# Two-layer local attention after a state-space block, on eight cores: first keys and queries transposed before the next h, and the last tiles' residual sums and h transpositions moved

**Profiler page.** The page is one execution under the profiler, slowest core; times in us unless marked ns, Lnnn a source line. Parts: engine busy times, 40 slices in busy tenths (PEclk is TensorE's granted clock), DMA queues, the critical chain, the costliest instruction groups (busy, mean ns, idle before and its releaser), DMA issues.

```text
span 382.5 us, 6668 instructions; the slowest of 8 cores (378.1 to 382.5 us)
## 1 busy us (share of the span) xinstructions
PE 335.2 (88%) x2382; PEld 273.2 (71%) x2382; DVE 281.1 (74%) x815; ACT 227.3 (59%) x505; POOL 169.8 (44%) x159
## 2 busy tenths in 40 slices
PE   7797878799999999979797898997999997989982
PEld 4485746678777868758576698895787886679871
DVE  3664877988976948878697658866797797756674
ACT  0584767767462238777796664245888886553330
POOL 2203544553664956285956022125738768002120
PEclk9987999989999999999999999998999999899995
DMA  7900005000600000000001700060000000000001
GB/s 173 324 18 0 1 30 191 1 2 0 233 0 3 3 0 0 2 0 3 2 18 41 266 15 2 2 232 0 0 3 3 1 2 21 3 2 14 2 0 69
DMA packets 4902, 16.02 MB, mean 42 GB/s; under 512 B 646, under 2 KB 2054, under 8 KB 4358
## 3 DMA queue, kind: packets, MB, share of 16 engines
q1 hardware_dynamic: 4870, 15.60, 12.2%
HBM read 14.29 MB, written 0.66 MB: 39 GB/s over the span
## 4 chain that ended last, share of the span: by engine, by line
PE 42%; DVE 30%; ACT 11%; issue 8%; POOL 7%; DMA 2%; POOLq 0%; SPq 0%; DVEq 0%; ACTq 0%
PE psum L399 7%; PE psum L401 5%; PE psum L400 5%; DVE Pm L1627 5%; DVE cacc L943 5%; PE psum L1453 5%; POOL rnk L1722 3%; PE psum L1422 2%; PE psum L451 2%; PE psum L583 2%; POOL rk L1726 2%; DMA stage<-w_in 2%; PE psum L1435 2%; DVE gg L1957 2%; ACT ggT_hi L1928 2%
## 5 line engine op out<-in xcount | busy, mean ns | idle before, releaser
L1523 ACT ACTIVATE Pm<-Pm,nb,s8q 128x256 f32<-128x256 f32 x80 | 47.1, 590 | 16.9 <-DVE nb L1632 16.8
L399 PE MATMUL psum<-hnT_hi,w_hi 128*128 128x384 f32 (+3 forms) x88 | 28.4, 322 | 5.2 <-DVE hnT_lo L1839 5.2
L1710 POOL TENSOR_TENSOR t<-t 128x512 f32<-128x512 f32 x10 | 13.0, 1298 | 38.0 <-DVE t L1360 38.0
L1928 ACT ACTIVATE ggT_hi<-gg 128x384 fp32r<-128x384 f32 (+3 forms) x24 | 11.3, 472 | 30.6 <-DVE gg L1957 30.6
L943 DVE SCALAR_TENSOR_TENSOR cacc<-convx,msm,cacc 128x256 f32<-128x256 f32 x36 | 26.2, 730 | 4.0 <-ACT cacc L689 3.1
L1627 DVE CUSTOM_DVE_ANT_0 Pm<-psum,mask_sets 128x256 f32<-128x256 f32 x80 | 29.1, 420 | 0.0
L399 PE MATMUL psum<-wqkv_hi,hT_hi 128*128 128x512 f32 x64 | 27.4, 428 | 0.0
L400 PE MATMUL psum<-hnT_lo,w_hi 128*128 128x384 f32 (+3 forms) x88 | 27.2, 309 | 0.0
L401 PE MATMUL psum<-hnT_hi,w_lo 128*128 128x384 f32 (+3 forms) x88 | 27.1, 308 | 0.0
L451 PE MATMUL psum<-idle_data,ones 128*64 128x256 f32 x92 | 24.1, 416 | 2.5 <-DVE ones L1084 2.2
L401 PE MATMUL psum<-wqkv_hi,hT_lo 128*128 128x512 f32 x64 | 25.7, 401 | 0.0
(11 more groups left out here) (252 smaller groups left out, 1132.6 us busy)
## 6 DMA issues: line engine op xcount, KB each, us to landing
stage<-wqkv SPq DMA_DIRECT2D x2, 1536.0 KB, 8.3
stage<-w SPq DMA_DIRECT2D x2, 1386.0 KB, 8.4
tab<-rot SPq DMA_DIRECT2D x2, 768.0 KB, 11.5
stage<-w SPq DMA_DIRECT2D x2, 768.0 KB, 9.9
stage<-w_in SPq DMA_DIRECT2D x2, 612.0 KB, 7.7
xin<-x_in SPq DMA_DIRECT2D x4, 256.0 KB, 10.9
stage<-wo SPq DMA_DIRECT2D x2, 512.0 KB, 9.2
stage<-w_out SPq DMA_DIRECT2D x1, 512.0 KB, 10.9
```

The source lines that it names most:

```text
L399: pe.matmul(dst, hi_w, hi_x, start=start, stop=False, skip_group_check=True)
L1523: last = act.activation(Pm[:, at, :, :], Pm[:, at, :, :], ACT.Exp, bias=nb[:, head:head + 1], scale=s8q[:, head:head + 1], accum_out=rs[:, ...
L1710: gp.tensor_tensor(t1[:, 1, :] if into is None else into[:], t1[:, 1, :], t2[:, 1, :], ALU.add).then_inc(a_ksum, 1)
L1928: act.activation(ggT_hi[0:w, c, 0:tokens(b)], gg[c % 2][0:w, 0:tokens(b)], ACT.Copy).then_inc(f_gghi, 1)
```

**Old kernel.**

- time, median of 3 runs: 384.4 us (383.96 to 385.71)
- the profiled execution: 384.24 us
- its span on the slowest core: 382.5 us (cores: 378.1 to 382.5)
- TensorE busy: 335.2 us, 88%
- VectorE busy: 281.1 us, 74%
- ScalarE busy: 227.3 us, 59%
- GpSimd busy: 169.8 us, 44%
- chain that ended last, by engine: TensorE 42%, VectorE 30%, ScalarE 11%, GpSimd 7%, issue 8%, DMA 2%

**Task.**

```python
x = x + _layernorm(_L0_attn_ref(_layernorm(x), ...))   # state-space block (mamba), 8 heads
x = x + _layernorm(_L0_ffn_ref(_layernorm(x), ...))    # two layers of what follows

h = shift_token(x)                  # second half of the features from the token before
q, k, v = split(h @ wqkv, 3)        # 8 heads of 64
q = l2norm(q) * qs;  k = l2norm(k) * ksc
q, k = rotary_xpos(q, k)
o = local_attention(q, k, v)        # windows of 128: own tile and the one before, scale 8
x = x + o @ wo
h = layernorm(shift_token(x)) * lg + lb
a, g = split(h @ w1 + b1, 2)
x = x + (a * gelu(g)) @ w2 + b2
```

**Change tried.** Ahead of step 3, TensorE no longer transposes h of tile 4 between keys and queries: `transpose_k` and `transpose_q` of tile 3 follow each other, and five calls of `keep_busy` instead of ten stand behind them. ScalarE copies values, keys and queries before `tail_x(2)`. The h of tile 4 is transposed in step 3, between the two score halves, which now stand in a row with nothing else between; the first key projection comes after both. ScalarE makes its high half ahead of the first exponentials, VectorE its low half between the two maxima, and the key rotation follows the second maxima. In steps 4 and 5 of layer 0 (`late_x`), `tail_sum` goes from ahead of the key rotation to behind the query rotation, and the h transposition, its high half and its low half each go behind the other work of the step's end: behind the second `weigh_v`, behind `spread`, behind `normalise`. The arithmetic is the same.

```diff
--- before.py
+++ after.py
@@ -664,13 +664,9 @@
             within(i)
             project_out(pe, i - 1)
             project_v(pe, 0, Q0)
-            keep_busy(pe, 2, 4)
             transpose_k(pe, 0, Q0)
-            keep_busy(pe, 2, 3)
-            pe.wait_ge(m_X, 2)
-            transpose_h(pe, 0, Q0 + 1, bank=6, keys_out=KV0)
             transpose_q(pe, 0, Q0)
-            keep_busy(pe, 2, 3)
+            keep_busy(pe, 2, 5)
 
         def mamba_scalar(act):
             def normed(g):
@@ -809,11 +805,10 @@
             squares(act, 0, Q0, 0)
             values(act, 0, KV0)
             keys_hi(act, 0, KV0, bank=6)
-            tail_x(act, 2)
             values(act, 0, Q0)
             keys_hi(act, 0, Q0)
-            shifted_hi(act, 0, Q0 + 1, bank=6)
             queries_hi(act, 0, Q0)
+            tail_x(act, 2)
 
         def statistics(ve, tiles, buffers, bn, mv, var, count, at=slice(0, MT)):
             st6, mv_sb, var_sb, _ = buffers
@@ -1140,7 +1135,6 @@
             residual(ve, i - 1)
             keys_lo(ve, 0, KV0, bank=6)
             keys_lo(ve, 0, Q0)
-            shifted_lo(ve, 0, Q0 + 1, bank=6)
             queries_lo(ve, 0, Q0)
 
         def power(gp, dst, src, signal, t=slice(0, MT)):
@@ -1457,10 +1451,17 @@
 
             def step(i):
                 first, last = i == Q0, i == TILES - 1
+                late_x = l == 0 and Q0 < i < Q0 + 3
                 scores(i, 0)
-                if not last:
+                if l == 0 and first:
+                    pe.wait_ge(m_X, 2)
+                    transpose_h(pe, 0, Q0 + 1, keys_out=Q0)
+                    scores(i, 1)
                     project_k(pe, l, i + 1)
-                scores(i, 1)
+                else:
+                    if not last:
+                        project_k(pe, l, i + 1)
+                    scores(i, 1)
                 if l == 0 and first:
                     gated_transpose(pe, TILES - 1)
                 if not last:
@@ -1482,15 +1483,16 @@
                 weigh_v(i, 0)
                 if not last:
                     transpose_q(pe, l, i + 1)
-                if i + 2 < TILES:
+                if i + 2 < TILES and not late_x:
                     transpose_h(pe, l, i + 2, keys_out=i + 1)
                 spread_sums(pe, l, i)
                 weigh_v(i, 1)
+                if late_x:
+                    transpose_h(pe, l, i + 2, keys_out=i + 1)
 
             if l == 0:
                 pe.wait_ge(m_y, ONE + TILES - NSTATE)
                 pe.wait_ge(m_r, ONE + TILES - NSTATE - 1)
-                pe.wait_ge(a_hT_lo, Q0 + 1 - KV0 + 1)
             else:
                 transpose_k(pe, l, Q0)
                 transpose_q(pe, l, Q0)
@@ -1560,6 +1562,8 @@
                     outputs(i - 1)
                 if Q0 < i < Q0 + 4:
                     ffn_weights_hi(i - Q0 - 1)
+                if l == 0 and first:
+                    shifted_hi(act, 0, Q0 + 1)
                 exps(i, 0)
                 if not last:
                     squares(act, l, i + 1, 1)
@@ -1578,9 +1582,12 @@
                     queries_hi(act, l, i + 1)
                 if l == 0 and Q0 < i < Q0 + 3:
                     tail_x(act, i - Q0 + 2)
-                if i + 2 < TILES:
+                    spread(i)
                     shifted_hi(act, l, i + 2)
-                spread(i)
+                else:
+                    if i + 2 < TILES:
+                        shifted_hi(act, l, i + 2)
+                    spread(i)
                 if l == LAYERS - 1:
                     if first:
                         act.activation(shifts[:, KV0:TILES], shifts[:, KV0:TILES], ACT.Copy, scale=-1.0).then_inc(m_norm, 1)
@@ -1655,14 +1662,18 @@
 
             def step(i):
                 first, last = i == Q0, i == TILES - 1
+                late_x = l == 0 and Q0 < i < Q0 + 3
                 maxima(i, 0)
                 if not first:
                     outputs(i - 1)
-                if l == 0 and Q0 < i < Q0 + 3:
-                    tail_sum(ve, i - Q0 + 2)
-                if not last:
+                if l == 0 and first:
+                    shifted_lo(ve, 0, Q0 + 1)
+                    maxima(i, 1)
                     rotate(ve, l, i + 1, 1)
-                maxima(i, 1)
+                else:
+                    if not last:
+                        rotate(ve, l, i + 1, 1)
+                    maxima(i, 1)
                 if last:
                     group_statistics(ve, l * FG, 0)
                     group_normalise(ve, l * FG, 0)
@@ -1671,11 +1682,13 @@
                     if l == 0 and first:
                         gated_lo(ve, TILES - 1)
                     rotate(ve, l, i + 1, 0)
+                if late_x:
+                    tail_sum(ve, i - Q0 + 2)
                 if not first:
                     attention_residual(ve, l, i - 1)
                 elif l == 0:
                     residual(ve, TILES - 1)
-                if l == 0 and Q0 < i < Q0 + 3:
+                if late_x:
                     tail_x1_statistics(ve, i - Q0 + 2)
                 probs(i, 0)
                 if not last:
@@ -1688,9 +1701,11 @@
                 else:
                     group_scaled(ve, l * FG)
                     group_low(ve, l * FG, 0)
-                if i + 2 < TILES:
+                if i + 2 < TILES and not late_x:
                     shifted_lo(ve, l, i + 2)
                 normalise(i)
+                if late_x:
+                    shifted_lo(ve, l, i + 2)
                 if l == 0 and i < Q0 + 2:
                     tail_statistics(ve, i - Q0 + 3)
```

**Effect.** New time over old: 0.9846, so faster.

The changed kernel took **378.62 us** in the median of five runs (378.13 to 378.95, and one of 399.34 in which the clock of one die was disturbed and which the comparison leaves out); the kernel before 384.5. The ratio is 0.9846, 95% interval 0.9812 to 0.9881. The profiled execution took 378.13 us. Predicted were 378.5, range 376.2 to 381.5.

A forecast was written before the change was run, and what follows sets the result against it. It took the slowest core's chain to be bound by fill and short transpositions ahead of the first scores, then TensorE's waits for X in steps 4 and 5. 384.24 - 1.9 - 1.85 - 1.95 = 378.5 us, range 376.2 to 381.5.

The forecast's parts named there:

- Part 1: Up to the first scores of step 3: half the fill and the h transposition gone, scores 3.0 us earlier.
- Part 2: Step 3: the h chain now runs between the score halves, so 1.9 of the 3.0 us are left.
- Part 3: Steps 4 and 5: sum moved and h transposed late, saving 1.85 us in step 4 and 1.95 in step 5.
- The 0.4 of the sum: Steps 4 and 5: taking the line 882 sum from ahead of the key rotation brings the rotation forward 0.40 us.
- rival B: Steps 4 and 5: only the sum's 0.4 us each, X or late h still gating; 381.5 us, chance 0.06.
- Sum: Whole kernel: savings of 1.9, 1.85 and 1.95 us, the whole 5.7 arriving at the end; 378.5 us.
- the late core keeps its lateness: All cores: savings must come on every core, and the slowest, core 4, stays late; cores differ by 4.4 us.
- Rival A: Step 3: the handover gives nothing, h so late that the key rotation ends as before; 380.4 us, chance 0.08.
- D: Step 3 keeps 3.0 us, ScalarE's wait hidden, and low-clock stretches leave the slowest core; 376.6 us, chance 0.05.
- Rival C: Half the fill gone, TensorE at 1.2 GHz from first scores through step 3, some 12 us; 386.9 us, chance 0.06.
- the 0.7 us of idle time: Step 3: TensorE idles some 0.7 us ahead of the key projection, waiting for h's low half; clock stays 1.00.

The follow-up runs named there:

- experiment 1: The changed kernel with its handover alone, steps 4 and 5 put back as in the kernel before: 383.32 us, ratio 0.9965.
- experiment 2: The kernel before with only the edits of steps 4 and 5: 380.48 us, ratio 0.9876.
- experiment 3: The changed kernel with the h of steps 4 and 5 transposed at its old place, the tail's sum still moved: 382.4 us, ratio 0.9918.
- experiment 4: The changed kernel with the tail's sum back ahead of the key rotation in steps 4 and 5, h still late: 380.89 us, ratio 0.9878.
- experiment 5: The changed kernel without its five fill calls ahead of the first scores: 380.68 us, ratio 0.9896.
- experiment 6: The changed kernel with key projection and key rotation back between the two score halves of step 3: 379.5 us, ratio 0.9858.
- experiment 7: The kernel of experiment 6 with three fill calls in TensorE's wait for the low half of h: 380.84 us, ratio 0.9887.
- experiment 8: The changed kernel with h transposed last in every step of both layers that transposes one: 378.83 us, ratio 0.9845.
- experiment 9: The changed kernel with the first h ahead of both score halves, key projection and rotation between them, three fill calls: 378.47 us, ratio 0.9828.

**Why the prediction was right, and where its terms were off.**

- **Part 1**, 3.0 us at the scores: 3.38 by the biases. The mechanism is as told (fill in one block, then scores at once). The advance was sized too small: from the keys' transposition to the scores it was 134.68 - 131.29 = 3.39 us, where I had 1.32 + 2.4 = 3.72. I had added durations, and a row's duration reaches into the next row's start: the two transpositions of 0.60 and 0.66 took the queue 1.09, the fill of 2.37 took it 2.30.
- **Part 2**, 1.9 us left, so 1.1 given back: 1.10 given back, 2.28 left. The chain came as worked out: hT_lo right behind the first maxima, TensorE's idle stretch 0.88 us (said 0.7), ScalarE's wait 0.99 (said a microsecond).
- **Part 3**, 1.85 and 1.95 us: 1.84 and 1.93. The 0.4 of the sum measured 0.39 by itself, so rival B's "0.4 each" is just what the kernel without the late h does. Missed: the 0.15 us of step 6, where `nb` now falls into a piece of GpSimd's work; I followed step 5 only up to the next maxima.
- **Sum**: 5.7 said, 5.90 by the yardstick; +0.38 on part 1 and -0.18 in the rest. That all of it would arrive at the end did not hold core by core: the mean core is 4.9 us earlier, as more cores meet the low clock behind the steps. The time came out near the forecast because the slowest core of the changed kernel is not as late ahead of the change as the one of before was (128.2 against 130.0 us in the profiled executions). To that extent 378.5 against 378.6 is luck. The prediction's "the late core keeps its lateness" failed too: core 4 was the slowest, and core 2 is now.
- **Rival A** is refuted by experiment 1, **B** by the profile and experiments 2 to 4. **D**'s 3.0 us for part 2 did not come. Its other half did in step 4, where no core falls any more, but over the mean of the cores the later falls cost more than that saves.
- **Rival C** named the right danger and the wrong size. The granted clock stayed 1.00 in step 3, but not by itself: taking the five calls away, or letting TensorE wait 1.79 and not 0.88 us for hT_lo, brings it down (experiments 5 and 6). The score halves in a row are worth 0.83 us by their order, and beside that they fill the wait. The prediction said of the 0.7 us of idle time that step 3 stays nearly as busy; that was true for this order of the halves and false for the other, and the prediction had put no value on the order. The rule of the Trainium skill that it weighed ("TensorE: Matmul & The Clock Gate", Part 1: The HAM clock gate), that the throttled clock is the default and activity releases it, agrees with experiments 5 to 7 in direction. The price of such a fall in step 3 was 0.5 to 2.0 us on a core.

**What to carry to other kernels.**

A transposition that needs a late tile belongs behind the work that needs nothing of it: 1.45 us a step here, and nothing at all in the steps where the tile is in time (experiment 8). Where work is moved into a handover, follow the first product through all its stages in series: 1.1 of 3.4 us came back there, and putting the long series first (experiment 9) won 0.8 of that again. Before fill is removed or a wait lengthened, check the granted clock on every core, since some cores fall and others don't in the same execution. And judge an edit of a microsecond between two instructions of one core, then by the mean of the cores, and only last by the slowest core, which adds up every fall it met.

**What the runs showed of the hardware.**

**Falls of the clock outside the change decide the spread of one version.** Beside step 3 every version shows short stretches at the lower clock, in the first 100 us and near 200, 258, 319 and 365 us, on some cores and not on others. The same program, the late h without the moved sum (experiment 4), by core:

```profile
core 0: 371.2 us, clock 0.983
...
core 4: 379.1 us, clock 0.957
```

Windows of core 0:

```profile
10.00:40.00 30.00, 23.25 (x147) 17.31 (x145) 19.70 (x68) 20.53 (x47) 5.77 (x11) 1.00 0.32 107
...
197.00:207.00 10.00, 8.13 (x58) 5.91 (x60) 8.70 (x40) 6.49 (x19) 1.95 (x2) 1.00 0.76 288
...
254.00:264.00 10.00, 8.11 (x57) 6.55 (x58) 8.06 (x30) 6.32 (x20) 4.63 (x5) 1.00 0.00 0
```

and of core 4:

```profile
10.00:40.00 30.00, 23.76 (x122) 18.08 (x120) 17.52 (x63) 18.65 (x42) 5.91 (x10) 0.83 0.33 108
...
197.00:207.00 10.00, 7.97 (x67) 6.25 (x66) 7.47 (x36) 6.68 (x20) 5.88 (x3) 0.83 0.28 90
...
254.00:264.00 10.00, 7.92 (x45) 5.82 (x44) 6.71 (x20) 4.80 (x10) 5.59 (x5) 0.86 0.01 2
```

In the steps of layer 0 these two cores agree within 0.05 us. Of the 7.9 us between their spans, 3.9 arise ahead of them (the fixed piece of work starts at 126.28 and 130.16), 1.5 between the biases of step 7 and the first of layer 1, and 2.5 behind that. In all versions that first late stretch takes 59.8 us where the clock holds near 200 us and mostly 61.4, in some cases 60 to 61 or 61.7, where it falls; the one behind it takes 113.5 where it holds near 258 and 319 and mostly 116.0 where it falls, with some values between. The slowest core of some profiled executions, cut at these places (us):

| kernel | core | up to the fixed piece | layer-0 steps | behind them | span |
|---|---|---|---|---|---|
| before | 4 | 130.0 | 76.6 | 175.9 | 382.5 |
| changed | 2 | 128.2 | 70.7 | 177.4 | 376.3 |
| experiment 1 | 3 | 130.2 | 74.3 | 177.4 | 382.0 |
| experiment 4 | 4 | 130.2 | 71.6 | 177.4 | 379.1 |
| experiment 6 | 0 | 129.2 | 72.9 | 175.8 | 377.9 |
| experiment 7 | 4 | 130.0 | 71.6 | 177.4 | 378.9 |

In the profiled executions this accounts for experiments 1 and 4 lying above their sums. That of experiment 1 was reckoned from the kernel before, and its slowest core is 1.5 us longer behind the steps; that of experiment 4 was reckoned from the changed kernel, and its slowest core is 2.0 us later ahead of them.

**The change has more late falls than the kernel before.** In two profiled executions of the changed kernel 12 of 16 cores take 116.0 us behind the first biases of layer 1, in the one of before 1 of 8. The mean spans of the other executions say the same, 4.9 us gained where the steps gave 5.9. So do experiments 6 and 7: in 6 all eight cores had 59.8 in the first late stretch, in 7 only one of eight, and over six and five executions the mean span of a core is 374.4 and 375.7 us, although the steps of 7 are 0.9 us shorter on average. So an edit in step 3 shifts how many cores fall later, and that is more than chance in one execution; by what path is open.

**What the clock fell after.** Each time in step 3 that a fall was seen, TensorE had idled just ahead: 1.8 us in a row (experiments 5 and 6). With 0.88 us (changed kernel) and 0.35 (experiment 7) no core fell. In the kernel before, with 1.50 us for X in step 4, one core of eight fell, core 2; in experiment 1, with the same waits, none. Idle time alone does not say which core it takes: in experiment 6 all eight waited 1.8 us and six fell. The same holds near 200 us in experiment 4, where TensorE waited equally long on core 0, whose clock held, and on core 4, whose clock fell:

```profile
198.87 0.35 PE L399 MATMUL psum<-wo_hi,oT_hi 128*128 128x256 f32 x1 [2.04 <-DVE oT_lo L1661]
```

```profile
202.79 0.36 PE L399 MATMUL psum<-wo_hi,oT_hi 128*128 128x256 f32 x1 [2.03 <-DVE oT_lo L1661]
```
